# Taking every bias by a product on TensorE in an embedding-mean and projection kernel

## The edit

Every operation takes its bias by the matmul that operations 0 to 19 had. The loads of spread biases, their five buffers, the copies into PSUM and their semaphores are gone; the storage `late` keeps its size.

```diff
@@ -27,7 +27,6 @@
 ROW_RING = 12
 BANKS = 4
 OUTS = 4
-SPREADS = 5
 DIAGONALS = 16
 
 
@@ -77,10 +76,6 @@
     begin = [min(n for n, w in enumerate(work) if w[1] == q) for q in range(TILES)]
     turn = [None] + [b - TURN_LEAD for b in begin[1:]]
 
-
-    spreads = [e for e in range(len(VISITS)) if e >= ALONE]
-    seeds = {n: i for i, n in enumerate(n for n, w in enumerate(work) if w[2] >= ALONE)}
-    seeds_by = {s: max(i for n, i in seeds.items() if work[n][2] == e) + 1 for s, e in enumerate(spreads)}
     none = float(1 << 24)
 
     with ExitStack() as ctx:
@@ -126,14 +121,14 @@
         w_lo = sb("w_lo", [P, RING, depth, chunk], F32R)
 
 
-        late = sb("late", [P, (OUTS + SPREADS) * chunk], F32)
+        LATE = 9 * chunk
+        late = sb("late", [P, LATE], F32)
         out_sb = late[:, 0:OUTS * chunk].rearrange("p (b n) -> p b n", n=chunk)
-        bias_wide = late[:, OUTS * chunk:].rearrange("p (b n) -> p b n", n=chunk)
         room = [0]
 
         def early(size):
             room[0] += size
-            assert room[0] <= (OUTS + SPREADS) * chunk
+            assert room[0] <= LATE
             return late[:, room[0] - size:room[0]]
 
         valid = early(TILES * seq).rearrange("p (q s) -> p q s", s=seq)
@@ -182,8 +177,6 @@
         w_hi_ready = sem("w_hi_ready")
         w_lo_steps = sem("w_lo_steps")
         w_lo_ready = sem("w_lo_ready")
-        spread_landed = [sem(f"spread_landed{j}") for j in range(SPREADS)]
-        seeded = sem("seeded")
         projected = sem("projected")
         copied = sem("copied")
         stored = [sem(f"stored{b}") for b in range(OUTS)]
...
@@ -322,26 +314,20 @@
                 v, q, _ = work[n]
                 j, b = v % RING, n % BANKS
                 pe.wait_ge(w_lo_ready, v + 1)
-                if n in seeds:
-                    pe.wait_ge(seeded, seeds[n] + 1)
-                else:
-                    if n >= BANKS:
-                        pe.wait_ge(copied, n - BANKS + 1)
-                    c = loads[v]
-                    pe.matmul(out_ps[b], bias_pick[:, c:c + 1].to_broadcast([P, P]), bias_parts[:, :],
-                              start=True, stop=False)
+                if n >= BANKS:
+                    pe.wait_ge(copied, n - BANKS + 1)
+                c = loads[v]
+                pe.matmul(out_ps[b], bias_pick[:, c:c + 1].to_broadcast([P, P]), bias_parts[:, :],
+                          start=True, stop=False)
                 if n == begin[q]:
                     pe.wait_ge(user_hi_ready, q + 1)
                 for k in range(depth):
-                    pe.matmul(out_ps[b], user_hi[:, q, k, :], w_hi[:, j, k, :], start=False, stop=False,
-                              skip_group_check=n in seeds)
-                    pe.matmul(out_ps[b], user_hi[:, q, k, :], w_lo[:, j, k, :], start=False, stop=False,
-                              skip_group_check=n in seeds)
+                    pe.matmul(out_ps[b], user_hi[:, q, k, :], w_hi[:, j, k, :], start=False, stop=False)
+                    pe.matmul(out_ps[b], user_hi[:, q, k, :], w_lo[:, j, k, :], start=False, stop=False)
                 if n == begin[q]:
                     pe.wait_ge(user_lo_ready, q + 1)
                 for k in range(depth):
-                    mm = pe.matmul(out_ps[b], user_lo[:, q, k, :], w_hi[:, j, k, :], start=False, stop=(k == depth - 1),
-                                   skip_group_check=n in seeds)
+                    mm = pe.matmul(out_ps[b], user_lo[:, q, k, :], w_hi[:, j, k, :], start=False, stop=(k == depth - 1))
                 mm.then_inc(projected, 1)
 
             pe.wait_ge(bias_rounded, 3)
@@ -377,19 +363,6 @@
                 if n >= OUTS:
                     act.wait_ge(stored[n % OUTS], 16 * (n // OUTS))
                 act.activation(out_sb[:, n % OUTS, :], out_ps[n % BANKS], ACT.Copy).then_inc(copied, 1)
-
-            def spread(s):
-                if s >= SPREADS:
-                    act.wait_ge(seeded, seeds_by[s - SPREADS])
-                c = VISITS[spreads[s]][0]
-                act.dma_start(bias_wide[:, s % SPREADS, :], bias_line[:, columns(c)].partition_broadcast(P)
-                              ).then_inc(spread_landed[s % SPREADS], 16)
-
-            def seed(n):
-                s = spreads.index(work[n][2])
-                act.wait_ge(spread_landed[s % SPREADS], 16 * (s // SPREADS) + 16)
-                act.wait_ge(copied, n - BANKS + 1)
-                act.activation(out_ps[n % BANKS], bias_wide[:, s % SPREADS, :], ACT.Copy).then_inc(seeded, 1)
 
             act.wait_ge(bias_landed, 32)
             act.activation(bias_parts[0:2 * QUAD, :], bias_raw[0:2 * QUAD, :], ACT.Copy).then_inc(bias_rounded, 1)
@@ -404,12 +377,6 @@
                     if n == turn[q]:
                         user_high(q)
                 copy_out(n)
-                if n + BANKS in seeds:
-                    seed(n + BANKS)
-                for s in range(len(spreads)):
-                    if s < SPREADS and n == ALONE - BANKS - SPREADS - 2 + s or s >= SPREADS and n + BANKS in seeds and (
-                            seeds[n + BANKS] + 1 == seeds_by[s - SPREADS]):
-                        spread(s)
                 for v in range(RING, len(loads)):
                     if last[v - RING] + HIGH_LAG == n:
                         high(v)
```

More of the change, by code:

```diff
@@ L193, in build_program @@
         bias_rows = bias_dram.rearrange("(c n) -> c n", n=chunk)
-        bias_line = bias_dram.rearrange("(o n) -> o n", o=1)
         block = ctx.enter_context(nc.Block())
```

## The program it belongs to

```python
valid = sequence_ids < emb_table.shape[0]            # (512, 200)
safe_ids = jnp.where(valid, sequence_ids, 0)
seq_emb = emb_table[safe_ids]                         # (512, 200, 512)
seq_emb = seq_emb * valid[..., None].astype(seq_emb.dtype)
denom = jnp.maximum(valid.sum(axis=1, keepdims=True).astype(seq_emb.dtype), 1.0)
user_repr = seq_emb.sum(axis=1) / denom               # (512, 512)
logits = user_repr @ proj_w + proj_b                  # (512, 12500)
```

## Where the time went without the edit

| what | value |
|---|---|
| time, median of 3 runs | 380.33 us (378.87 to 380.7) |
| the profiled execution: time, span | 378.66 us, 376.9 us |
| granted TensorE clock, mean | 0.968 of full speed |
| TensorE matmul busy | 325.4 us (86%), 1504 instructions |
| VectorE busy | 228.4 us (61%) |
| ScalarE busy | 196.2 us (52%) |
| of it, copies of the bias into PSUM, L392 | 80, 592 ns each |
| matmuls of a bias, L331 | 20 |
| DMA bytes, all queues | 110.81 MB |
| of it, q10 (the queue of the spread biases) | 13.57 MB, 11.3% of 16 engines' span |

### Profiler output for the unedited kernel

One profiled execution on the slowest core, in us unless ns is written; L12 is line 12 of the kernel. 1 busy time (PEld: TensorE's weight loads), 2 busy tenths in 40 slices (PEclk: granted clock), 3 DMA queues, 4 the chain that ended last, 5 costly groups with the idle time before them and its releaser, 6 DMA issues.

```text
span 376.9 us, 4630 instructions
## 1 busy us (share of the span) xinstructions
PE 325.4 (86%) x1504; PEld 268.5 (71%) x1504; DVE 228.4 (61%) x403; ACT 196.2 (52%) x248; POOL 148.7 (39%) x144
## 2 busy tenths in 40 slices
PE   0898819999878199949979986999999999999996
PEld 0777718888556188838868865878888888888885
DVE  8998673708999896139985518970037775453000
ACT  1645700235666134258734237854378887887431
POOL 4777777762655637705677772200000000000000
PEclk9999978999999789998999996999999999999999
DMA  8999646999999849996699999475999999984222
GB/s 282 383 387 384 218 123 190 338 388 393 394 388 319 262 115 328 393 393 210 179 366 334 396 388 365 129 224 165 352 395 393 393 362 363 347 283 161 90 99 92
DMA packets 58149, 110.81 MB, mean 294 GB/s; under 512 B 8030, under 2 KB 51728, under 8 KB 58124
## 3 DMA queue, kind: packets, MB, share of 16 engines
q1 hardware_dynamic: 39292, 73.22, 52.9%
q0 software_dynamic: 11200, 23.71, 19.1%
q10 hardware_dynamic: 7632, 13.57, 11.3%
HBM read 97.88 MB, written 25.60 MB: 328 GB/s over the span
## 4 chain that ended last, share of the span: by engine, by line
PE 44%; DVE 20%; DMA 19%; SPq 6%; issue 5%; ACT 3%; DVEq 1%; ACTq 0%
PE out_ps L336 14%; PE out_ps L338 14%; DMA logits_dram<-late 14%; PE out_ps L343 14%; DVE w_lo L503 10%; DVE acc L563 8%; SPq L212 6%; DMA w_raw<-weight_dram 5%; ACT w_hi L366 2%; PE user_ps L310 1%; ACT late L379 1%; PE user_ps L318 1%; DVE keys L466 1%; DVEq L204 1%; DVE mean L569 1%
## 5 line engine op out<-in xcount | busy, mean ns | idle before, releaser
L247 POOL DMA_INDIRECT rows<-table_dram,pick x140 | 148.4, 1060 | 89.6 <-DVE acc L563 47.6
L503 DVE TENSOR_TENSOR w_lo<-w_raw,w_hi 128x500 fp32r<-128x500 f32 x184 | 124.5, 678 | 85.3 <-ACT w_hi L366 79.9
L336 PE MATMUL out_ps<-w_hi,user_hi 128*128 128x500 f32 x400 | 158.4, 396 | 10.1 <-DVE w_lo L503 9.6
L338 PE MATMUL out_ps<-w_lo,user_hi 128*128 128x500 f32 x400 | 157.3, 393 | 0.0
L379 ACT ACTIVATE late<-out_ps 128x500 f32<-128x500 f32 x100 | 58.3, 583 | 117.6 <-PE out_ps L343 68.4
L343 PE MATMUL out_ps<-w_hi,user_lo 128*128 128x500 f32 x400 | 106.9, 389 | 0.0
L336 PEld LDWEIGHTS out_ps<-w_hi,user_hi 128*128 128x128 f32 x400 | 76.7, 192 | 26.6 <-DVE w_lo L503 10.5
L366 ACT ACTIVATE w_hi<-w_raw 128x2000 fp32r<-128x2000 f32 x46 | 85.9, 1867 | 16.7 <-DMA w_raw<-weight_dram 12.1
L338 PEld LDWEIGHTS out_ps<-w_lo,user_hi 128*128 128x128 f32 x400 | 76.7, 192 | 15.2
L343 PEld LDWEIGHTS out_ps<-w_hi,user_lo 128*128 128x128 f32 x400 | 75.8, 190 | 15.4
L563 DVE SCALAR_TENSOR_TENSOR acc<-rows,weight,acc 128x512 f32<-128x512 f32 x99 | 69.4, 750 | 15.3 <-DMA rows<-table_dram,pick 15.1
(11 more groups left out here) (44 smaller groups left out, 48.6 us busy)
## 6 DMA issues: line engine op xcount, KB each, us to landing
w_raw<-weight_dram SPq DMA_DIRECT2D x46, 1000.0 KB, 13.0
logits_dram<-late SPq DMA_DIRECT2D x100, 250.0 KB, 6.5
late<-bias_dram ACTq DMA_DIRECT2D x53, 250.0 KB, 6.0
rows<-table_dram,pick POOLq DMA_INDIRECT x140, 6.1
late<-ids_dram SPq DMA_DIRECT2D x1, 300.0 KB, 3.1
late<-ids_dram SPq DMA_DIRECT2D x1, 100.0 KB, 2.1
late<-bias_dram SPq DMA_DIRECT2D x2, 48.8 KB
```

The lines of the kernel that those rows point to most:

```text
L247: pool.indirect_dma_start(rows[:, n % ROW_RING, :], None, table_dram, bass.IndirectOffsetOnAxis(pick[:, q, k:k + 1].bitcast(U32), 0), boun ...
L336: pe.matmul(out_ps[b], user_hi[:, q, k, :], w_hi[:, j, k, :], start=False, stop=False, skip_group_check=n in seeds)
L338: pe.matmul(out_ps[b], user_hi[:, q, k, :], w_lo[:, j, k, :], start=False, stop=False, skip_group_check=n in seeds)
L503: ins = dve.tensor_tensor(w_lo[:, j, k, :], w_raw[:, j, k, :], w_hi[:, j, k, :].bitcast(F32), ALU.subtract)
```

## Measured

Change in run time: +0.56%.

The changed kernel takes 382.19 us (median of 20 runs), the kernel before, run again beside it, 380.0 us (20 runs): ratio 1.0056, 95% interval 1.0034 to 1.0078, that is 2.2 us slower (1.3 to 3.0). The profiled execution of the changed kernel took 381.55 us with a span of 379.7 us, 2.8 us more than before.

What follows compares the result with a forecast made beforehand. The prediction took TensorE to bound the kernel from tile 3's start to the end, but not in tiles 1 and 2. 9.7 us of products less a 4.7 us earlier start gave +5.0 us, 385.3 us, range 382 to 389.

Steps and rivals of the forecast that it cites:

- The tail: Operations 56 to 99, behind tile 3's turning of the mean: 44 bias products at 0.22 us add 9.7 us.
- the path ahead of tile 3: Parts of tiles 1 and 2, where TensorE is not the limit: net, tile 3 starts 4.7 us earlier.
- two stretches: In tiles 1 and 2, a ScalarE copy waits 18.8 us for a store: 4.0 us saved in each.
- The relief: Ahead of tile 3: without spread loads and copies into PSUM, 4.0 us saved twice, 8.0 us in all.
- The products ahead of tile 3: Three bias products before the first stall, five before the second, seven before tile 3's turning: 3.3 us of delay.
- the first two terms: Bias products ahead of tile 3: three before the first stall, 0.7 us, and five before the second, 1.1 us.
- The copies into PSUM: Ahead of the rounding of weights: one copy gone, about 0.6 us with some 0.4 us around it.
- the 18.8 us: Parts of tiles 1 and 2: a ScalarE copy waits this long for a store, twice; each store estimated 3.0 us earlier.
- Its rival: Operations 22 to 56: all idle time goes, 80 products leave +1.8 us, 382.1 us; chance of the same time 0.15.

## Review

### Why the prediction had the way right and the size wrong

The main cause of the measured outcome: the 44 operations from the turning of tile 3's mean to the end are bound by TensorE and pay a bias product each, 9.7 us more in the two traces (123.3 to 132.95 us); and tile 3 starts 6.9 us earlier, because the loads of spread biases no longer hold up the weight loads and stores. The difference is +2.8 us in the profiled spans and +2.2 us in the medians (ratio 1.0056, interval 1.0034 to 1.0078).

- **The tail was right.** For these 44 operations the prediction took 44 products at 0.22 us, 9.7 us, all on the path to the end. The traces have 9.7 us, and with these 44 products left out the kernel took 372.48 us, 8.1 us under the kernel before and 10.3 under the changed one.

- **The step that failed is the path ahead of tile 3, and with it the net of that part.** The prediction let the chain of store, rounding of weights and mean set the start of tile 3 after the change too: 4.0 us sooner in each of two stretches (8.0 us of relief), less 3.3 us for the products that would delay it, so 4.7 us in all. In the trace after, TensorE waits for nothing from the mean of tile 1 on: the waits for `w_lo` (9.6 us before) and for the means of tiles 2 and 3 (2.3 us) are gone, and TensorE's own work sets the start. Tile 3 starts 6.9 us earlier in the traces; and the kernel without the 44 products of the tail, which keeps all of the change ahead of tile 3, took 8.1 us less than the kernel before (6.0 to 10.3).

- **The relief was larger than the 8.0 us.** With every bias of operations 20 to 99 left out, and so no products to pay, the kernel took 10.4 us less than the kernel before by the medians (370.26 against 380.62; interval 9.1 to 13.4). The two stores that the prediction estimated 3.0 us shorter are 4.2 and 4.3 us shorter with five instead of 53 loads. In the profiled executions it is 8.9 us, by the last additions to the means of tiles 1 and 3; before:

```profile
130.74 0.70 DVE mean L569
...
252.90 0.70 DVE mean L569
```

after:

```profile
130.79 0.70 DVE mean L536
...
244.05 0.69 DVE L536 TENSOR_TENSOR mean<-mean,acc 128x512 f32<-128x512 f32 x1 [1.19 <-issue]
```

without these biases:

```profile
131.81 0.70 DVE mean L538
...
245.06 0.70 DVE mean L538
```

  From first to last it is 122.16 us before, 113.26 after, and 113.25 without these biases. The profiled execution of the kernel before took 378.66 us, 1.3 under the median of that kernel (380.0), so the traces show the relief at the low end.

- **The products ahead of tile 3 were mis-sized, as far as the traces show it.** The prediction counted three before the first stall (TensorE's wait for `w_lo`), five before the second and seven behind it, 0.7 + 1.1 + 1.5 = 3.3 us, as if they delayed the mean one after the other. For the first two terms nothing shows: VectorE's mean is not later with products (113.26 us) than without (113.25). The likely reason, which no run separates, is that the waited store stands behind weight loads in a full queue, and when it lands is set by the queue and not by when it is issued. What is left is that TensorE comes to the turning 2.0 us after VectorE has the mean (244.05 + 0.69 = 244.74, turning at 246.75). So in the traces 8.9 - 2.0 = 6.9 stands in place of 8.0 - 3.3 = 4.7. Of 36 products in this part, 8 us of work, about 2 us reach the end; the times of the kernels with and without them (372.48 and 370.26 us, both without the tail's) say 2.2 us, but with intervals too wide to tell that from 3.3. The rest fills idle time: without any bias TensorE waited 4.1 us for the means of tiles 2 and 3 and ran at the lower clock behind one of these waits.

- **The 6.9 us of the traces carry about 1 us either way.** The kernel without the tail's products is the same up to there, and its trace has 114.15 us between the turnings of tiles 1 and 3, so tile 3 starts 8.0 us earlier than before:

```profile
131.70 1.11 PE user_ps L310 x4
...
245.85 0.44 PE user_ps L310 x4
```

  The lower clock behind the mean of tile 1 ended sooner in it: the granted clock from 131 to 136 us was 0.63 there, 0.64 before, and 0.50 in the trace after. VectorE's mean varies as well, with 111.78 us in that trace against 113.26.

- **The relief came from the loads, as the prediction said.** The kernel before with five instead of 53 loads and all its copies took 370.79 us against 380.62 us; the one without any bias, so without the copies too, 370.26 us. The copies into PSUM were given about 1 us a stretch; in the times they make 0.5 us in all, less than these runs resolve. That longer operations merely hid the stalls is refuted by the same two kernels, which keep the short operations and wait 1.1 and 0.4 us for `w_lo` where the kernel before waited 9.6. One reading was off without changing the sum: the 18.8 us that the prediction has a copy of ScalarE wait are the time of the store from its issue to its landing; the longest single wait of ScalarE for a store there is 6.5 us.

- **Its rival came true.** The prediction named a case in which all idle time ahead of tile 3 goes and TensorE alone sets the end, at 382.1 us, and gave 0.15 to a time that stays the same. That case is what the trace after shows: 20.00 us busy of every 20 from 140 to 360 us at full clock, and 382.19 us. A clue stood in the prediction's own numbers: of the 15.8 us in which TensorE idles there, a relief of 8.0 us leaves 7.8, and the 36 products added there are 8 us of work, which fills them, so the later chain would have been TensorE's. Two chains run side by side, TensorE's and VectorE's, so the later of the two counts; the prediction added the prices of both in one sum.

What the change is worth is therefore a trade: by the medians the 48 loads that were left out cost the kernel 9.8 us, the copies about 0.5, and the products about 12.5, of which the tail's 10.3 can't be hidden, since TensorE is busy there without a gap.

### What to carry to other kernels

Price work that is added to an engine separately in the stretches where it is the limit and in those where it idles: 44 products in the bound tail cost 10 us, 36 in a part with gaps about 2. Where relief and added work fall on two chains that meet, work out when each arrives and take the later one; a single sum of all terms can count a delay that the other chain hides. Small loads in a second queue are not free when the DMA engines are full: leaving out 48 loads of 250 KB saved 9.8 us here, and in a full stretch the queue of weights and stores took up the share that they left.

### What the runs showed of the hardware

What one queue gave up went here to the queue that had work waiting: from 148 to 168 us the share of SyncE's queue rose from 64.2% to 80.0% of the 16 engines when the spread loads (16.7%) were gone. The gathers stayed at 23.7% and 22.7%; in both traces GpSimd was then waiting for a buffer before its next gather, 9.56 us and 6.54 us. The Trainium skill says in "DMA: Bandwidth & Descriptors", section "Queues, rings and completion order", that each DMA engine takes turns among the queue rows for which it has work; these shares fit that, though no trace here shows the turns themselves.

A wait of 4.95 us cost TensorE more than its length: the eight matmuls behind it took 3.41 us (168.84 to 172.25), the same eight of the operation ahead of it 1.81 us (161.01 to 162.82), so some 1.6 us more on top of the wait.
